# Mixer and experts on one core: the pieces of the mixer's stages placed anew, and y's first product on ScalarE

**Trace summary.** One profiled execution on the slowest core, in us unless ns is written; L12 is line 12 of the kernel. 1 busy time (PEld: TensorE's weight loads), 2 busy tenths in 40 slices (PEclk: granted clock), 3 DMA queues, 4 the chain that ended last, 5 costly groups with the idle time before them and its releaser, 6 DMA issues. The chain is left out here.

```text
span 5597.3 us, 72259 instructions
## 1 busy us (share of the span) xinstructions
PE 4941.3 (88%) x24243; PEld 4023.8 (72%) x24243; DVE 4199.3 (75%) x4130; ACT 3354.2 (60%) x6835; POOL 3380.4 (60%) x3845
## 2 busy tenths in 40 slices
PE   6888888888888888888888888888869999999999
PEld 5766766677666676667766667666658888888887
DVE  4999999999999999999999999999973222222221
ACT  6777767777777776777777777677632222222222
POOL 5888888888888877888888888788840000000000
PEclk7898899899999889999999988899879999999999
DMA  2111111111111111111111111111122101011010
GB/s 87 46 50 50 48 52 57 48 50 48 50 54 50 49 48 53 54 51 50 48 50 52 50 50 48 53 50 51 46 76 68 46 23 46 23 46 45 23 46 16
DMA packets 139305, 272.40 MB, mean 49 GB/s; under 512 B 12561, under 2 KB 46225, under 8 KB 138546
## 3 DMA queue, kind: packets, MB, share of 16 engines
q1 hardware_dynamic: 138936, 267.77, 14.7%
HBM read 216.86 MB, written 50.86 MB: 48 GB/s over the span
## 5 line engine op out<-in xcount | busy, mean ns | idle before, releaser
L350 POOL TENSOR_TENSOR dbh<-du,b_rep 128x1020 f32<-128x1020 f32 x1024 | 2417.5, 2361 | 610.5 <-PE h_tok L459 607.0
L797 DVE TENSOR_TENSOR_SCAN dbh<-da,dbh 128x1024 f32<-128x1024 f32 x1024 | 2330.3, 2276 | 0.5 <-ACT da L685 0.3
L685 ACT ACTIVATE da<-delta,neg_a 128x255 f32<-128x255 f32 x4096 | 1698.4, 462 | 414.1 <-DVE dbh L797 408.5
L459 PE MATMUL h_tok<-ident,dbh 128*128 128x128 f32 x8192 | 1281.7, 299 | 501.2 <-DVE y_t L815 475.4
L459 PEld LDWEIGHTS h_tok<-ident,dbh 128*128 128x128 f32 x8192 | 1001.9, 152 | 852.5 <-DVE dbh L797 605.1
L815 DVE SCALAR_TENSOR_TENSOR y_t<-h_tok,c_tok,y_t 128x512 f32<-128x512 f32 x1920 | 1328.0, 730 | 147.5 <-PE h_tok L459 145.2
L422 PE MATMUL ring<-xn,w_big 128*128 128x256 f32 x4096 | 1042.9, 404 | 81.9 <-DVE x_t L789 77.5
L1150 DVE SCALAR_TENSOR_TENSOR g_lo<-g,wf,g_hi 128x512 fp32r<-128x512 f32 x256 | 192.3, 751 | 1070.4 <-ACT g_hi L1112 1070.4
L422 PEld LDWEIGHTS ring<-xn,w_big 128*128 128x128 f32 x4096 | 801.1, 204 | 206.6 <-DVE x_t L789 84.7
L1108 ACT ACTIVATE g<-h_ps,early 128x512 f32<-128x512 f32 x256 | 176.3, 689 | 1012.9 <-PE h_ps L1056 1012.9
L314 POOL TENSOR_TENSOR cv<-cv,taps 128x512 f32<-128x512 f32 x384 | 497.6, 1296 | 28.5 <-ACT taps L615 26.9
(11 more groups left out here) (119 smaller groups left out, 4897.9 us busy)
## 6 DMA issues: line engine op xcount, KB each, us to landing
b_rep<-b_scr SPq DMA_DIRECT2D x512, 256.0 KB, 3.1
x_t<-in_x SPq DMA_DIRECT2D x32, 512.0 KB, 4.6
x<-in_x SPq DMA_DIRECT2D x32, 512.0 KB, 4.6
x_scr<-x SPq DMA_DIRECT2D x32, 512.0 KB, 4.3
tn_scr<-d SPq DMA_DIRECT2D x32, 512.0 KB, 2.6
tn<-tn_scr SPq DMA_DIRECT2D x32, 512.0 KB, 6.8
x2t<-x_scr SPq DMA_DIRECT2D x32, 512.0 KB, 5.4
out<-x2t SPq DMA_DIRECT2D x16, 1024.0 KB, 5.1
```

The costliest lines, as they stand in the source:

```text
L350: pool.tensor_tensor(slot[:, :, 1:T], du[:, half, :, 1:T], rep, ALU.mult)
L459: mm = pe.transpose(h_tok[:, ts, d * P:d * P + P], dbh[:, unit % HS, d, ts * P:ts * P + P], ident[:, :])
L685: last = act.activation(da[:, unit % DS, d, 1:T], delta[:, k % 2, HT * half + d, 1:T], ACT.Exp, scale=neg_a[:, HT * half + d, n:n + 1])
L797: dve.tensor_tensor_scan(h, da[:, unit % DS].rearrange("p a t -> p (a t)"), h, 0.0, ALU.mult, ALU.add).then_inc(h_ready, 1)
```

**Starting point.**

| | before |
|---|---|
| time, median of 3 runs | 5604.28 us (5599.4 to 5604.39) |
| the profiled execution's own time, and its span | 5599.06 us, 5597.3 us |
| PE (TensorE) busy | 4941.3 us (88%) |
| DVE (VectorE) busy | 4199.3 us (75%) |
| ACT (ScalarE) busy | 3354.2 us (60%) |
| POOL (GpSimd) busy | 3380.4 us (60%) |
| mean granted TensorE clock | 0.918 |

**Task.**

```python
x = x + mixer(layer_norm_over_channels(x))          # x: (2, 512, 64, 64)
x = x + experts(layer_norm_over_channels(x))

def mixer(x):
    xn = layernorm(x) * ln_w + ln_b
    xin, z = split(xn @ in_proj_w.T)                # 2 x 1024
    xs = silu(causal_conv4(xin) + conv_b)
    dt, Bm, Cm = split(xs @ x_proj_w.T)             # 32, 16, 16
    delta = softplus(dt @ dt_proj_w.T + dt_proj_b)
    h = exp(delta * A) * h + delta * xs * Bm        # for every token, 16 states
    y = sum over states of h * Cm  + xs * D
    return (y * silu(z)) @ out_proj_w.T
```

**Patch.** The first product of each half (`n == 0`) leaves `add_y` on VectorE and becomes `first_y` on ScalarE, a Copy from `h_tok` with the scale C; a new semaphore `y_begun` counts it. All engines' pieces are given new units, written out as a chain of `if unit == ...`, and `RING` gets a new order. The first chunk is written out apart, and the last normalization (`rstd2`, `scale2`, the store and `sum_tokens`) moves into an added last round of the loop.

```diff
-RING = ((TB2, -1), (TB3, -1), (XIN0, 1), (XIN1, 1), (XIN2, 1), (OUT01, -1), (XIN3, 1), (OUT23, -1), (Z01, 1),
-        (MEAN1, 2), (TB0, 0), (X_PROJ, 1), (MEAN2, -1), (DT0, 1), (DT1, 1), (DT2, 1), (DT3, 1), (TURN_C, 1), (TB1, 0),
-        (VAR1, 2), (Z23, 1), (Z45, 1), (Z67, 1), (VAR2, -1))
+RING = ((TB2, -1), (XIN0, 1), (TB3, -1), (XIN1, 1), (OUT01, -1), (XIN2, 1), (XIN3, 1), (OUT23, -1), (Z01, 1),
+        (MEAN1, 2), (Z23, 1), (X_PROJ, 1), (MEAN2, -1), (DT0, 1), (DT1, 1), (TB0, 0), (TURN_C, 1), (Z45, 1),
+        (VAR1, 2), (TB1, 0), (DT2, 1), (DT3, 1), (Z67, 1), (VAR2, -1))
...
+        def added(g):
+
+            return g - g // STATES
+
+        def wait_y(eng, g, ts):
+
+            if g < 0:
+                return
+            if g % STATES == 0:
+                eng.wait_ge(y_begun, g // STATES * TS + ts + 1)
+            else:
+                eng.wait_ge(y_added, (added(g) - 1) * TS + ts + 1)
...
                 for ts in range(TS):
-                    ge(pe, y_added, (g - 1) * TS + ts + 1)
+                    wait_y(pe, g - 1, ts)
...
+            def first_y(k, half):
+
+                if half == 0:
+                    act.wait_ge(*was_read(k, TURN_C))
+                if k:
+                    act.wait_ge(ring_mm, made(k - 1, TB3 if half else TB1))
+                g = k * UNITS + STATES * half
+                for ts in range(TS):
+                    act.wait_ge(h_turned, g * TS + ts + 1)
+                    act.activation(y_t[:, half, ts, :], h_tok[:, ts, :], ACT.Copy,
+                                   scale=c_tok[:, k % 2, ts, 0:1]).then_inc(y_begun, 1)
...
-                if unit == 0:
-                    dve.wait_ge(*was_read(k, TURN_C))
-                if n == 0 and k:
-                    dve.wait_ge(ring_mm, made(k - 1, TB3 if half else TB1))
                 for ts in range(TS):
                     dve.wait_ge(h_turned, g * TS + ts + 1)
-                    src, acc, cn = h_tok[:, ts, :], y_t[:, half, ts, :], c_tok[:, k % 2, ts, n:n + 1]
-                    if n == 0:
-                        dve.tensor_scalar(acc, src, cn, None, ALU.mult).then_inc(y_added, 1)
-                    else:
-                        dve.wait_ge(y_added, g * TS + ts - 1)
-                        dve.scalar_tensor_tensor(acc, src, cn, acc, ALU.mult, ALU.add).then_inc(y_added, 1)
+                    wait_y(dve, g - 1, ts)
+                    acc = y_t[:, half, ts, :]
+                    dve.scalar_tensor_tensor(acc, h_tok[:, ts, :], c_tok[:, k % 2, ts, n:n + 1], acc, ALU.mult,
+                                             ALU.add).then_inc(y_added, 1)
```

More of the change, by code:

```diff
@@ L242, in _ @@
             store_b(0)
-            for k in range(CHUNKS + 1):
-                scans, prepare, normalize, finish = runs(k)
+            for k in range(CHUNKS + 2):
+                scans, prepare, normalize, finish, late = runs(k)
                 if scans:
                     sp.wait_ge(b_stored, (k + 1) * 16)
-                if not scans:
+                if k == CHUNKS:
                     sp.wait_ge(ring_mm, made(CHUNKS - 1, Z67))
@@ L259, in _ @@
                         load_x(k + 2)
-                    if p == 13 and finish:
+                    if p == 13 and 1 <= k <= CHUNKS:
                         store_x2(k - 1)
@@ L356, in _ @@
             keep_tail(0)
-            for q in range(4):
-                for j in range(TAPS - 1):
-                    add_tap(0, q, j)
+            add_tap(0, 0, 0)
+            add_tap(0, 0, 1)
+            add_tap(0, 0, 2)
+            add_tap(0, 1, 0)
+            add_tap(0, 1, 1)
+            add_tap(0, 1, 2)
+            add_tap(0, 2, 0)
+            add_tap(0, 2, 1)
+            add_tap(0, 2, 2)
+            add_tap(0, 3, 0)
+            add_tap(0, 3, 1)
+            add_tap(0, 3, 2)
+            keep_tail(1)
             make_du(0, 0)
             make_carry(0, 0)
-            for k in range(CHUNKS + 1):
-                scans, prepare, normalize, finish = runs(k)
+            for unit in range(UNITS):
+                inject(0, unit)
+                if unit == 6:
+                    make_du(0, 1)
+                elif unit == 8:
+                    add_tap(1, 0, 0)
+                elif unit == 11:
+                    add_tap(1, 0, 1)
+                elif unit == 12:
+                    add_tap(1, 0, 2)
+                elif unit == 13:
+                    add_tap(1, 1, 0)
+                elif unit == 14:
+                    add_tap(1, 1, 1)
+                elif unit == 15:
+                    make_carry(0, 1)
+                    add_tap(1, 1, 2)
+                elif unit == 18:
+                    add_tap(1, 2, 0)
+                elif unit == 19:
+                    add_tap(1, 2, 1)
+                    add_tap(1, 2, 2)
+                    add_tap(1, 3, 0)
+                elif unit == 20:
+                    add_tap(1, 3, 1)
+                    add_tap(1, 3, 2)
+                    keep_tail(2)
+                elif unit == 26:
+                    make_du(1, 0)
+                elif unit == 27:
+                    first_decay(1, 0)
+                elif unit == 30:
+                    make_carry(1, 0)
+            for k in range(1, CHUNKS + 2):
+                scans, prepare, normalize, finish, late = runs(k)
                 for unit in range(UNITS):
@@ L367, in _ @@
                         inject(k, unit)
-                        if unit == 2 and not first_of_image(k):
+                    if unit == 1:
+                        if scans and not first_of_image(k):
                             first_decay(k, 1)
-                        if unit == 5:
+                    elif unit == 6:
+                        if scans:
                             make_du(k, 1)
-                        if unit == 7:
-                            make_carry(k, 1)
-                    if k >= 2 and unit == 6:
-                        sum_tokens(k - 2)
@@ L382, in _ @@
                             make_du(k + 1, 0)
-                        if unit == 30 and not first_of_image(k + 1):
+                    elif unit == 27:
+                        if prepare and not first_of_image(k + 1):
                             first_decay(k + 1, 0)
-                        if unit == 31:
+                    elif unit == 30:
+                        if prepare:
                             make_carry(k + 1, 0)
-            sum_tokens(CHUNKS - 1)
         @block.tensor
@@ L493, in _ @@
             pe.wait_ge(wi_sem, 16)
-            for m in range(DT):
-                for part in range(2):
-                    in_tile(0, m, part)
+            in_tile(0, 0, 0)
+            in_tile(0, 0, 1)
+            in_tile(0, 1, 0)
+            in_tile(0, 1, 1)
+            in_tile(0, 2, 0)
+            in_tile(0, 2, 1)
+            in_tile(0, 3, 0)
+            in_tile(0, 3, 1)
+            in_tile(0, 4, 0)
+            in_tile(0, 4, 1)
+            in_tile(0, 5, 0)
+            in_tile(0, 5, 1)
+            in_tile(0, 6, 0)
+            in_tile(0, 6, 1)
+            in_tile(0, 7, 0)
+            in_tile(0, 7, 1)
+            in_tile(0, 8, 0)
+            in_tile(0, 8, 1)
+            in_tile(0, 9, 0)
+            in_tile(0, 9, 1)
+            token_mean(1, MEAN1, x_t)
+            in_tile(0, 10, 0)
+            in_tile(0, 10, 1)
+            in_tile(0, 11, 0)
+            in_tile(0, 11, 1)
             pe.wait_ge(wrest_in, 48)
@@ L499, in _ @@
             x_proj(0, 1)
-            for q in range(4):
-                dt_pair(0, q)
+            dt_pair(0, 0)
+            dt_pair(0, 1)
             turn_c(0)
[L503 to L506, removed]
+            in_tile(0, 12, 0)
+            in_tile(0, 12, 1)
+            in_tile(0, 13, 0)
+            in_tile(0, 13, 1)
             token_mean(1, VAR1, sq)
-            for m in range(DT + 6, DT + 8):
-                for part in range(2):
-                    in_tile(0, m, part)
@@ L512, in _ @@
-            for k in range(CHUNKS + 1):
-                scans, prepare, normalize, finish = runs(k)
+            dt_pair(0, 2)
+            dt_pair(0, 3)
+            in_tile(0, 14, 0)
+            in_tile(0, 14, 1)
+            in_tile(0, 15, 0)
+            in_tile(0, 15, 1)
+            for unit in range(UNITS):
+                turn_h(0, unit)
+                if unit == 2:
+                    in_tile(1, 0, 0)
+                    in_tile(1, 0, 1)
+                    in_tile(1, 1, 0)
+                elif unit == 3:
+                    in_tile(1, 1, 1)
+                elif unit == 4:
+                    in_tile(1, 2, 0)
+                elif unit == 5:
+                    in_tile(1, 2, 1)
+                    in_tile(1, 3, 0)
+                elif unit == 6:
+                    in_tile(1, 3, 1)
+                elif unit == 8:
+                    in_tile(1, 4, 0)
+                elif unit == 9:
+                    in_tile(1, 4, 1)
+                elif unit == 10:
+                    in_tile(1, 5, 0)
+                    in_tile(1, 5, 1)
```

(186 more changed lines are left out.)

374 lines of the change are left out of this document (258 added, 116 removed), and 3 rows, old and new, of the table IN_AT.

**Effect.** The kernel now needs 5.4% less time.

The changed kernel takes 5302.67 us (median of 4 runs, 5301.44 to 5303.9) against 5603.68 us before: 301 us less, a ratio of 0.9464 with a 95% interval of 0.9448 to 0.9481. The span of the profiled execution went from 5597.3 to 5300.1 us. The experts behind the mixer take what they took: from the start of VectorE's last scan to the end of the span it is 1466.8 us in both traces. All of the gain lies in the mixer.

A forecast was written before the change was run, and what follows sets the result against it. The prediction took VectorE to set the mixer's pace, with the experts behind it untouched. From 5604 us it took 89 for the moved products and 65 for waiting won, giving 5450 us, range 5375 to 5545.

The forecast's parts named there:

- VectorE sets the pace: In the mixer VectorE is busy for 955.6 of 1010 us; ScalarE and GpSimd have room, TensorE is busy for 869.0.
- The first products cost VectorE 89 us: All 128 first products of y leave VectorE, 89 us; ScalarE takes them at about 587 ns each, 75 us in all.
- 65 of the 200 us of waiting are won: VectorE idles about 200 us in the mixer before additions to y, for the turned h; 65 us of it are won.
- The wait at the turn of the chunk: In one chunk, another of VectorE's waits for the turned h, 1.69 us, comes at the turn of chunks.
- The pile in unit 26 and its spreading: Longest wait, 3.50 us, where TensorE had three pieces in unit 26; the new placement spreads them over units 22 to 29.
- The crowded unit 29: Unit 29 now holds two delta pairs and two in-projection pieces; in the slower case it helps add 2 us per half chunk.
- TensorE does wait for ScalarE's product: Units 2 and 18 make TensorE wait until ScalarE has read h_tok; no separate size given.
- TensorE did not run short of time: Counter-term: with VectorE faster, the same TensorE work must fit into less time; no separate size given.
- The way to a slower kernel that was named: ScalarE late at its first product delays TensorE's next turn of h; 64 halves cost 128 us, 5643 us; slower: 0.10.

The follow-up runs named there:

- six moves: Kernel before with turn_c and turn_back at 27, gate at 29, half in_tile 10 at 28, scale1 at 29, first products on ScalarE, affine at 1, rstd2 at 2: 5509.8 us.
- one with three: Kernel before with turn_c and turn_back of pair 1 behind unit 27, scale1 behind unit 29, first products on ScalarE behind decays of units 2 and 18: 5464.7 us.

**Why the prediction was right in direction and wrong in size.**

Predicted were 5450 us, with 5375 to 5545 as the range; measured were 5302.67, against 5603.68 before. A chunk of 256 tokens has 32 units, numbered 0 to 31, and VectorE scans once in each.

**What caused the measured outcome.** VectorE paces the mixer, and it lost 185 us of waiting for the transposed h and 89 us of work. With the new placement alone the kernel took 5410.3 us, 193 us less than before; the moved first product brought the other 108 us on top of it. One move by itself brings over half of what the placement does: with nothing but VectorE's scaling of x moved from unit 30 to unit 29 the kernel before took 5499.3 us, 104 us less. That piece frees the PSUM ring bank into which TensorE writes next; TensorE had stood 2.39 us for it in a chunk, its next transposes were late and at half clock, and VectorE waited 1.39 us at unit 31 and 1.61 us at unit 1 of the next chunk. Both waits were zero with the move.

**VectorE sets the pace.** Right: it was busy for 955.55 of 1010 us in the mixer before and is for 1006.83 now. Taking 128 products off it on the new placement shortened the kernel by 108 us, although ScalarE took them up.

**The first products cost VectorE 89 us.** Right as a term; they were 89.2 us. On ScalarE they were put at 587 ns each, 75 us; each took 673 ns there, 86 us in all. What they bring depends on the rest: moved alone they brought 25 us, with the new placement 108. Moved alone they made ScalarE late with its decays, for which VectorE then waited 57.6 us; and VectorE waited another 60.6 us for a reciprocal root, which ScalarE made late because TensorE was late with the variance (3.91 us of waiting in a chunk).

**65 of the 200 us of waiting are won.** This is the step that failed. The waits were 193.6 us, and 185 of them were won. They had been read as a load that the change would thin out, by an estimate with no row behind its share. They are three places in each chunk, units 28, 31 and 1 (3.21, 1.39 and 1.61 us), and in all three TensorE is late; with the new placement alone all three are empty. The wait at the turn of the chunk had been given no cause; it was the same lateness as the one at unit 31, from a bank freed late, and one move took both.

**The pile in unit 26 and its spreading.** Here TensorE had the last delta pair, the turn of C and a turn back (the transposes of finished y) one behind the other. The place was right, the reading incomplete. Of the 3.21 us at unit 28, moving the turn of C and the turn back one unit later left 2.16 us, now as a wait of VectorE's gate for the turn back, and won 33 us. Spare matmuls that brought TensorE to about 0.9 of its clock there left 2.96 us and won nothing (5608.6 us); TensorE then stood 1.59 us for ScalarE's read of a ring bank, and its next work ran at half clock again. Both together left 1.81 us, with the clock fallen again to 0.71 and 0.60 in units 27 and 28. Moving the gate one unit later as well brought the waits back at units 29 to 31 (5608.9 us). The new placement as a whole leaves nothing. Placement alone against the scaling moved alone is 5499.3 - 5410.3 = 89 us, of which about 12 us are the earlier first scan (69.5 against 81.8 us in the traces); the rest is this wait, less 0.66 us a chunk of small new ones. Which of the moves takes it away is open: the changed kernel has in-projection pieces in units 18, 19 and 25 to 27, and a turn back in 28 that waits 3.9 us for its bank in the whole mixer, and this bundle was not taken apart.

**What stood against it.** The crowded unit 29 did no harm: VectorE waits nothing there. TensorE does wait for ScalarE's product, 25.9 us in the whole mixer, but VectorE doesn't feel it, as it has its scaling and the next scan to do at that point. TensorE did not run short of time either: in 1010 us it did 4835 matmuls in 872.16 busy us, where 4463 had taken 869.03, at a granted clock of 0.97 against 0.90. The way to a slower kernel that was named, ScalarE late at units 1 to 3, was real in part on the old placement (57.6 us of waits for the decay, with the product alone) and absent on the new one.

**What the sum left out.** The start, put at nothing: the first scan begins 13.8 us earlier, and it does so with the new placement alone too. The two pieces on x_t, most of whose waiting lies there, wait 25 us less, and new waits for ScalarE's decay are 6 us. With the measured terms the sum is 5604 - 89 - 185 - 25 + 6 = 5311 us, against 5302.7.

**What to carry to other kernels.**

Where one engine is busy for 95% of a stage, fold its idle times over the period of the loop: if they stand in a few fixed places, look for the late hand-over behind each, and don't put down a share of the sum. Follow each back two steps (VectorE waits for TensorE, TensorE for a bank, the bank for a piece of VectorE or ScalarE). Where one hand-over was behind the waits, at units 31 and 1, one piece moved by one unit took them whole and was worth 104 us, where the whole change is worth 301. Where several were, at unit 28, neither of two moves and no better clock took the wait away; it shrank or went to a later unit. And the parts of such a schedule don't add: 89 us of work taken off the pacing engine gave 25 us on the old places and 108 on the new, and a kernel that took over six moves of the new placement, or moves like them, was slower (5509.8 us) than one with three (5464.7).

**What the runs showed of the hardware.**

TensorE's clock fell to its half level after short idle stretches. In the kernel before it idled 1.15, 0.54 and 1.39 us in units 22 to 24 (of 3.50, 3.50 and 4.63 us), and units 25 to 27 then ran at a granted clock of 0.53, 0.50 and 0.50, that is 1.2 instead of 2.4 GHz; eight transposes took 1.9 us instead of 1.04, in the very units where the most work was placed. With eight spare matmuls a chunk put into units 20 to 25, units 25 to 27 ran at 0.90, 0.91 and 0.87. The Trainium skill, TensorE: Matmul & The Clock Gate, section "A second HAM failure mode: psum-queue depth-cycling", tells of a kernel in which TensorE idles briefly between groups of matmuls as it cycles through PSUM banks, and whose clock swings between the two levels. The trace of the kernel before agrees: nearly all the idle time of units 22 to 24 ended when VectorE had read `h_tok`, a PSUM tensor with one buffer for each token group.

A better clock was not time by itself. The kernel with spare matmuls had a mean granted clock of 0.943 against 0.918 and gained nothing (5608.6 us against 5603.0); the one with the earlier scaling had 0.927 and gained 104 us. The changed kernel's 0.965 came with bank waits gone, and how much of its gain the clock carries was not measured apart.
